# First layer's query rows in groups of four heads on 64 partitions, score tiles issued two by two

## What was changed

Layer 0's query rows are laid out anew. QB0 has, for each half c of the model width, 400 columns: four heads by 100 tokens, where a column holds one head on each 64 partitions. A tile of 128 rows is thus one matmul over 64 partitions, the tiles t and t+1 lie on different halves of the partitions, and they are issued one behind the other in tick 2 of each four. The 16 rows that are left of each of four groups form the last tile, which takes two matmuls over 128 partitions (QL0). ScalarE's exponentials of a pair move together into tick 1, and E has four buffers for two. GpSimd builds QB0 with four copies for eight, and QL0 beside it. The heads are taken in another order (QUADS0) and Wo and bv are permuted on the host to match; the products with V of a quad of heads are issued after tiles 3, 9, 11 and 12, where it was 3, 6, 9 and 12. The second layer is as it was. Left out below are buffers, masks and the permutation on the host.

```diff
+HPG = 4
+NGR = NH // HPG
+GP = HPG * HD
+GROWS = HPG * TOK
+PIECES = GROWS // P
+REST = GROWS - PIECES * P
+HALF = 2 * PIECES
+QUADS0 = [(0, 4, 1, 5), (8, 12, 9, 13), (2, 6, 10, 14), (3, 7, 11, 15)]
+QUAD0_OF = {3: 0, 9: 1, 11: 2, 12: 3}
...
-        QB0 = [sb(f"QB0_{h}", [P, (H0_COLS, H1_COLS)[h]]) for h in (0, 1)]
+        QB0, QL0 = sb("QB0", [P, KC, GROWS]), sb("QL0", [P, KC, NGR * REST])
...
-        E = [sb(f"E{n}", [P, KEYS]) for n in range(2)]
+        E = [sb(f"E{n}", [P, KEYS]) for n in range(4)]
...
+        def place_of(t):
+            return 2 * (t // HALF) + t % 2, t % HALF // 2
...
+        def ebuf(b, t):
+            return (b.par + t // 2) % 2 * 2 + t % 2
...
-            def scores0(b, t):
-                if t in (0, SEAM):
-                    pe.wait_ge(qb0_ready, b.n(KC, 2 if t else 1))
-                wait(pe, e0_ready, b.n(NT, t - 1))
-                wait(pe, s0_read, b.n(NT, t - 1))
-                scores(S0[alt(b, t)], QB0, K0[b.par], t).then_inc(s0_full, 1)
+            def scores0(b, tiles):
+                for t in tiles:
+                    if t in (0, HALF):
+                        pe.wait_ge(qb0_ready, b.n(KC, 2 if t else 1))
+                    wait(pe, e0_ready, b.n(NT, t - 1))
+                    wait(pe, s0_read, b.n(NT, t - 1))
+                for t in tiles:
+                    ps, K = S0[alt(b, t)], K0[b.par]
+                    if t == NT - 1:
+                        for c in range(KC):
+                            last = mm(ps[0:LAST_ROWS, 0:KEYS], QL0[:, c, :], K[:, c, :], start=(c == 0), stop=(c == KC - 1))
+                    else:
+                        g, piece = place_of(t)
+                        c, p0 = g // 2, g % 2 * GP
+                        last = mm(ps[0:P, 0:KEYS], QB0[p0:p0 + GP, c, piece * P:(piece + 1) * P], K[p0:p0 + GP, c, :])
+                    last.then_inc(s0_full, 1)
...
-                    weighted(b, t, C0, PT0, V0, c0_full)
+                    weighted(b, t, C0, PT0, V0, c0_full, [QUAD0_OF[t]] if t in QUAD0_OF else [], QUADS0)
...
-                    if k % 4 in (2, 3):
-                        t = 2 * (k // 4 + 1) + k % 4 - 2
+                    if k % 4 == 2:
                         if k // 4 == NG - 1:
-                            t -= 2 * NG
                             if prep:
                                 A.wait_read(pe, st, "k0b")
-                                scores0(prep, t)
-                        elif att0 and t < NT:
-                            scores0(att0, t)
+                                scores0(prep, (0, 1))
+                        elif att0:
+                            t = 2 * (k // 4 + 1)
+                            scores0(att0, range(t, min(t + 2, NT)))
...
-                wait(act, w0_ready, b.n(NT, t - 1))
-                nc.scalar.activation(E[q][0:n, :], S0[q][0:n, 0:KEYS], ACT.Exp, bias=nb0_of(t)).then_inc(e0_ready, 1)
+                wait(act, w0_ready, b.n(NT, t - 2 if t < 3 else t - 3))
+                nc.scalar.activation(E[ebuf(b, t)][0:n, :], S0[q][0:n, 0:KEYS], ACT.Exp, bias=nb0_of(t)).then_inc(e0_ready, 1)
...
-                    if k % 4 in (1, 2) and att0 and 2 * (k // 4) + k % 4 - 1 < NT:
-                        exp_all(att0, 2 * (k // 4) + k % 4 - 1)
+                    if k % 4 == 1 and att0:
+                        for t in range(k // 4 * 2, min(k // 4 * 2 + 2, NT)):
+                            exp_all(att0, t)
...
+            def by_group(c, q):
+                return nc.gpsimd.tensor_tensor(QB0[:, c, :].rearrange("p (h n) -> p h n", h=HPG), q.unsqueeze(1).to_broadcast([P, HPG, TOK]),
+                                               groupmask[:, 0:HPG].unsqueeze(2).to_broadcast([P, HPG, TOK]), ALU.mult)
+            def rest_rows(c, q):
+                m0 = HPG + c * NGR
+                return nc.gpsimd.tensor_tensor(QL0[:, c, :].rearrange("p (g r) -> p g r", g=NGR),
+                                               q[:, TOK - REST:TOK].unsqueeze(1).to_broadcast([P, NGR, REST]),
+                                               groupmask[:, m0:m0 + NGR].unsqueeze(2).to_broadcast([P, NGR, REST]), ALU.mult)
...
-                                gp.wait_ge(s0_full, att0.n(NT, (SEAM + 1, NT)[h]))
-                            by_head(QB0, h, QT[:, h, :], qb0_ready)
+                                gp.wait_ge(s0_full, att0.n(NT, (HALF, NT)[h]))
+                            if h:
+                                for c in range(KC):
+                                    rest_rows(c, QT[:, c, :])
+                            by_group(h, QT[:, h, :]).then_inc(qb0_ready, 1)
```

More of the change, by code:

```diff
@@ L128, in attention_ffn_kernel @@
         ident16 = sb("ident16", [P, P], BF16)
-        headmask = sb("headmask_sb", [P, HPC])
+        headmask, groupmask = sb("headmask_sb", [P, HPC]), sb("groupmask_sb", [P, HPG + KC * NGR])
         rope_c, rope_s = sb("rope_c_sb", [P, KEYS]), sb("rope_s_sb", [P, KEYS])
@@ L283, in alt @@
             return (b.par + t) % 2
-        EARLY = [("wq0", W["wq0"]), ("wk0", W["wk0"]), ("wv0", W["wv0"]), ("bq0", bq0), ("bk0", bk0), ("ident", ident), ("headmask", headmask)]
+        def ebuf(b, t):
+            return (b.par + t // 2) % 2 * 2 + t % 2
+        EARLY = [("wq0", W["wq0"]), ("wk0", W["wk0"]), ("wv0", W["wv0"]), ("bq0", bq0), ("bk0", bk0), ("ident", ident), ("headmask", headmask), ("groupmask", groupmask)]
         LATE = [("wo0", W["wo0"]), ("wq1", W["wq1"]), ("wk1", W["wk1"]), ("wv1", W["wv1"]),
@@ L462, in transposes, with weighted @@
                 last.then_inc(T.full, 1)
-            def weighted(b, t, C, PT, V, full):
-                for q in quads_of(t):
+            def weighted(b, t, C, PT, V, full, quads, heads):
+                for q in quads:
                     for c, (_, kn) in enumerate(KCH):
-                        for j in range(PER_Q):
-                            h = q * PER_Q + j
+                        for j, h in enumerate(heads[q]):
                             last = mm(C[j * CG:j * CG + VW, q * TOK:(q + 1) * TOK], V[b.par][0:kn, c, h, :],
@@ L511, in weighted0 @@
                 if b:
-                    if 0 in quads_of(t):
+                    if QUAD0_OF.get(t) == 0:
                         wait(pe, cx0_ready, b.n(1))
-                    if t == 0:
                         if not st.batch(1):
@@ L531, in weighted1 @@
                     T.wait_read(pe, st, ("pt1", t))
-                    weighted(b, t, C1, PT1, V1, c1_full)
+                    weighted(b, t, C1, PT1, V1, c1_full, quads_of(t), [range(q * PER_Q, (q + 1) * PER_Q) for q in range(NQ)])
             def scores1(st, t):
@@ L754, in read_weights @@
                 n = rows_of(t)
-                read(T, st, use, [(PT[:, :, t * P:t * P + n], TB[:, 0:KPAD].rearrange("p (c n) -> p c n", c=NKC)[:, :, 0:n], None)])
+                src = TB[:, 0:KPAD].rearrange("p (c n) -> p c n", c=NKC)[:, :, 0:n]
+                dst = PT[:, :, t * P:t * P + n]
+                if PT is PT0:
+                    if t == NT - 1:
+                        dst = PT[:, :, :].rearrange("p c (g r) -> p c g r", g=NGR)[:, :, :, PIECES * P:GROWS]
+                        src = src.rearrange("p c (g r) -> p c g r", g=NGR)
+                    else:
+                        g, piece = place_of(t)
+                        dst = PT[:, :, g * GROWS + piece * P:g * GROWS + (piece + 1) * P]
+                read(T, st, use, [(dst, src, None)])
             def exp_rest(b, t):
@@ L1182, in difference @@
                     T.wait_full(gp, use_step, ("pt0", t - 2))
-                nc.gpsimd.tensor_tensor(WT[q][0:n, 0:KEYS], E[q][0:n, :], ER[q][0:n, :], ALU.subtract).then_inc(w0_ready, 1)
+                nc.gpsimd.tensor_tensor(WT[q][0:n, 0:KEYS], E[ebuf(b, t)][0:n, :], ER[q][0:n, :], ALU.subtract).then_inc(w0_ready, 1)
             def step(st):
@@ L1288, in _ @@
             for q in (0, 1):
-                QB = (QB0, QB1)[q]
-                ms += [(QB[0][:, HALF0:H0_COLS], 0.0), (QB[1][:, 0:H1_PAD], 0.0),
-                       (WT[q][:, KEYS:KPAD], 0.0), (E1[q][:, KEYS:KPAD], 0.0), (V0[q][:, :, :, HD], 1.0), (V1[q][:, :, :, HD], 1.0)]
+                ms += [(WT[q][:, KEYS:KPAD], 0.0), (E1[q][:, KEYS:KPAD], 0.0), (V0[q][:, :, :, HD], 1.0), (V1[q][:, :, :, HD], 1.0)]
+            ms += [(QB1[0][:, HALF0:H0_COLS], 0.0), (QB1[1][:, 0:H1_PAD], 0.0)]
             for dst, value in ms:
@@ L1309, in _rope_tables, with _masks @@
     return np.ascontiguousarray(c), np.ascontiguousarray(s.astype(np.float32))
+def _masks():
+    import numpy as np
+    p = np.arange(P)
+    own = p[:, None] // HD % HPG == np.arange(HPG)[None]
+    last = p[:, None] // HD % HPG == PIECES
+    rest = [last & (np.arange(NGR)[None] == 2 * c + p[:, None] // GP) for c in range(KC)]
+    return np.where(np.concatenate([own] + rest, axis=1), np.float32(HD ** -0.5), np.float32(0.0)).astype(np.float32)
 def kernel(**inputs):
@@ L1318 @@
     cols = lambda v: v.reshape(KC, P).T
```

(6 more changed lines are left out.)

## The computation

```python
# layer 0 attention: 16 heads of 16, on LN(x) and ctx
scores = einsum('bhsd,bhnd->bhsn', Q, K) / sqrt(16)       # 16 x 16 heads x 100 x 361
top, idx = top_k(scores, 32); w = softmax(top)
x = x + (w @ V[idx]).reshape(B, S, 256) @ Wo.T + bo
# layer 0 ffn: 8 experts (top 2 by gate) and a shared one, relu^2, hidden 352
x = x + moe(LN(x))
# layer 1 attention: rope on Q and K, full softmax over the 361 keys
x = x + (softmax(Q1 @ K1.T / 4) @ V1).reshape(B, S, 256) @ Wo1.T
# layer 1 ffn: values and weights rounded to a grid in blocks of 32
x = x + grid(LN(x)) @ grid(W).T + b
```

## The kernel as it stood

| what | value |
|---|---|
| time, median of 3 runs | 1200.12 us (1199.69 to 1203.99) |
| the profiled execution: its own time / its span | 1199.89 us / 1198.1 us |
| granted TensorE clock over the span | 0.962 |
| TensorE matmul busy | 1016.4 us, 85% |
| VectorE busy | 1020.5 us, 85% |
| ScalarE busy / GpSimd busy | 758.8 / 759.6 us, 63% each |
| chain that ended last | TensorE 56%, VectorE 21%, issue 11%, ScalarE 6%, GpSimd 5% |

### Its profile

One profiled execution on the slowest core, in us unless ns is written; L12 is line 12 of the kernel. 1 busy time (PEld: TensorE's weight loads), 2 busy tenths in 40 slices (PEclk: granted clock), 3 DMA queues, 4 the chain that ended last, 5 costly groups with the idle time before them and its releaser, 6 DMA issues.

```text
span 1198.1 us, 26004 instructions
## 1 busy us (share of the span) xinstructions
PE 1016.4 (85%) x8388; PEld 698.1 (58%) x8388; DVE 1020.5 (85%) x3185; ACT 758.8 (63%) x1690; POOL 759.6 (63%) x1096
## 2 busy tenths in 40 slices
PE   4668788989989998988989998998989899888873
PEld 3335566666656666665656666665666666555642
DVE  3889898989899898989989898898989898996333
ACT  2655567576766667675766767575676767666641
POOL 3735654676767757675766767576776767665651
PEclk9879899999999999999999999999999999999997
DMA  6500000001000000100000000100000010000000
GB/s 205 170 2 29 17 24 23 17 14 36 14 20 29 21 17 16 34 14 23 27 21 30 14 23 15 30 20 21 29 20 18 14 36 14 7 26 8 13 8 7
DMA packets 25839, 33.83 MB, mean 28 GB/s; under 512 B 3394, under 2 KB 23146, under 8 KB 25706
## 3 DMA queue, kind: packets, MB, share of 16 engines
q1 hardware_dynamic: 25706, 32.18, 8.8%
HBM read 22.97 MB, written 1.64 MB: 21 GB/s over the span
## 4 chain that ended last, share of the span: by engine, by line
PE 56%; DVE 21%; issue 11%; ACT 6%; POOL 5%; DMA 0%; SPq 0%; POOLq 0%; DVEq 0%; another core or an unknown queue 0%; ACTq 0%
PE PA L424 16%; PE PB L424 9%; DVE V L1091 9%; PE TB L461 8%; PE S L424 7%; DVE R L1112 7%; PE C L424 5%; PE S0a L424 4%; PE S0b L424 4%; ACT XE L839 2%; POOL XN L1164 2%; DVE nb L1021 2%; PE PA L485 1%; DVE stats L927 1%; POOL rstd L1160 1%
## 5 line engine op out<-in xcount | busy, mean ns | idle before, releaser
L1112 DVE MATCH_REPLACE8 R<-V,R 128x361 f32<-128x361 f32 (+1 forms) x624 | 319.6, 520 | 0.0
L1091 DVE MAX8 V<-R 128x8 f32<-128x361 f32 (+1 forms) x624 | 301.3, 521 | 2.5
L1183 POOL TENSOR_TENSOR WT<-E,ER 128x361 f32<-128x361 f32 (+1 forms) x208 | 198.6, 956 | 131.3 <-ACT ER L762 131.3
L740 ACT ACTIVATE PT<-TB 128x384 f32<-128x384 f32 (+1 forms) x416 | 198.8, 478 | 109.8 <-PE TB L461 109.3
L424 PE MATMUL S<-K,QB 128*128 128x361 f32 (+1 forms) x424 | 166.0, 479 | 14.5 <-POOL K L1227 11.6
L1021 DVE TENSOR_REDUCE nb<-S 128x1 f32<-128x361 f32 (+1 forms) x196 | 101.9, 520 | 86.9 <-PE S L424 86.9
L461 PE MATMUL TB<-ident_sb,WT 128*128 128x128 f32 (+1 forms) x624 | 107.5, 282 | 27.1 <-POOL WT L1183 25.4
L762 ACT ACTIVATE ER<-R,nb 128x361 f32<-128x361 f32 (+1 forms) x208 | 123.0, 594 | 1.5 <-DVE R L1112 1.5
L901 ACT ACTIVATE E<-S,nb 128x361 f32<-128x361 f32 (+1 forms) x196 | 110.4, 563 | 14.8 <-DVE nb L1021 13.3
L461 PE MATMUL TB<-ident_sb,E 128*128 128x128 f32 (+1 forms) x624 | 105.2, 278 | 12.9 <-issue 5.5
L1197 POOL TENSOR_SCALAR nb<-V 128x1 f32<-128x1 f32 (+1 forms) x208 | 38.0, 192 | 119.6 <-DVE V L1091 105.2
(11 more groups left out here) (165 smaller groups left out, 2184.1 us busy)
## 6 DMA issues: line engine op xcount, KB each, us to landing
ctxT<-in_ctxT SPq DMA_DIRECT2D x32, 361.0 KB, 3.2
KS<-KP SPq DMA_DIRECT2D x32, 180.5 KB, 2.2
PT<-in_w_up SPq DMA_DIRECT2D x4, 704.0 KB, 5.8
PT<-in_w_down SPq DMA_DIRECT2D x8, 256.0 KB, 3.7
Xin<-in_x SPq DMA_DIRECT2D x16, 100.0 KB
QR<-QR SPq DMA_DIRECT2D x32, 50.0 KB, 1.8
out<-X SPq DMA_DIRECT2D x16, 100.0 KB
PT<-in_w_down SPq DMA_DIRECT2D x8, 96.0 KB, 3.9
```

The costliest lines, as they stand in the source:

```text
L740: last = nc.scalar.activation(dst, src, func if bias is None else ACT.Identity, **({} if bias is None else {"bias": bias}))
L1091: ins = nc.vector.max(out=V8[0:n, q, r, :], in_=src)
L1112: ins = nc.vector.match_replace(out=r_of(t)[0:n, :], in_to_replace=V8[0:n, q, r, :], in_values=src, imm_value=GONE)
L1183: nc.gpsimd.tensor_tensor(WT[q][0:n, 0:KEYS], E[q][0:n, :], ER[q][0:n, :], ALU.subtract).then_inc(w0_ready, 1)
```

## Measured

Change in run time: -1.6%.

| what | before | after |
|---|---|---|
| median of 6 runs | 1200.88 us (1199.69 to 1207.82) | 1182.35 us (1181.49 to 1185.82) |
| after / before, 95% interval | | 0.984 (0.9813 to 0.9867) |
| the profiled execution: its own time / its span | 1199.89 / 1198.1 us | 1185.82 / 1183.4 us |
| granted TensorE clock over the span | 0.962 | 0.958 |
| TensorE matmul busy | 1016.4 us | 985.6 us |

The account below looks back on a forecast made before the run. VectorE's work, about 64.3 us of a 69.1 us step, was the floor; about 2.9 us a step off TensorE's chain, 2.1 us passing through, over 15.5 steps gave 1200 - 33 = 1167 us. Predicted 1168 us, 8 in 10 between 1153 and 1190.

Parts of the forecast that it names:

- TensorE and VectorE are both nearly full: Steady part: TensorE busy 63.23 and VectorE 65.14 of 70 us, at the full granted clock.
- VectorE loses its time in waits for TensorE's second-layer scores: Steady part: VectorE waits for the second layer's scores 39.5 us in 600 us, 4.5 us a step.
- disjoint parts of the array overlap: Products with V: 24 instructions in 0.64 us, taken as showing that score tiles on two halves would overlap too.
- The size of the pair: Layer 0's score tiles: six pairs and the last tile cost 5.1 us a step for 8.7, so 3.6 us leave TensorE.
- its doubt: Score pairs: if the second tile starts only behind the first's second instruction, a pair costs 0.9 us; half the gain in doubt.
- What passes to the end: Whole step: of about 2.9 us off TensorE's chain, some 2.1 us get through, over 15.5 steps 33 us.
- The products with V of four heads: Layer 0's quad moved from tile 6 to tile 9: takes 0.64 us a step out of TensorE's stretch of the chain.
- The clock, which the prediction took as full: Steady part: TensorE's and VectorE's busy times were read at the full granted clock.
- The way to slower: Pairs don't overlap and early exponentials delay transposes by 0.56 us seven times a step: about 1212 us; slower given 0.05.

## Review

### Why the prediction was right in its direction and too large

The main cause of the measured gain is that the two score tiles of a pair run side by side on two halves of the array. With the same layout but the two tiles one by one, the kernel took 1225.5 us, slower than the kernel before (1.022 of it) and 43 us over the changed one. In a steady step (the work on one more batch) VectorE's waits for TensorE around the mixture of experts fell from 3.27 us to 1.71 us; 0.71 us were given back at the step's end, and the step went from 67.8 us to 66.95 us.

- That TensorE and VectorE are both nearly full, and that VectorE loses its time in waits for TensorE's second-layer scores: right. VectorE's busy time stayed (1020.5 and 1019.6 us), and the gain of a step, 0.85 us, is 1.56 us less of such waits and 0.71 us more at the step's end.
- That disjoint parts of the array overlap, inferred from the narrow products with V: right. The two tiles of a pair start within 10 ns of each other.
- The size of the pair, forecast at 0.61 us or little more (six pairs and the last tile in 5.1 us, so 0.65 us each): this term was mis-sized, and it carries the rest. A pair takes 0.80 us from start to next start, and the product ahead 0.09 us more, so about 0.89 us, and six pairs save 6 x (1.22 - 0.89) = 2.0 us; with the former tile 6, which took two products and 1.41 us (now the last tile takes two, 1.2 us for 0.61), it is some 2.2 us where 3.6 us were forecast. TensorE's busy time fell by 30.8 us in 16 batches, 1.9 us each. The prediction had named 0.9 us as its doubt, but for another reason: the second tile's instructions did not queue behind the first's. The forecast had no term for the change between 64 and 128 rows. At each change the last instruction ahead, of 361 columns, takes 0.39 to 0.40 us for 0.30 and the first behind 0.41 us for 0.30, and so it is for products of 128 rows too: in the kernel before, one of them took 0.71 us behind a transpose of 64 rows, and 0.61 us among products of 128 rows. The Trainium skill, in "TensorEngine Tiling (Array Packing)", section "Key Properties", says that a change of tiling mode drains the engine; the longer instructions on both sides of each change agree with that, and the page gives no time for it.
- What passes to the end, forecast as 2.1 us a step for 15.5 steps: measured 0.85 us in 11 steady steps, 5.1 us in the filling of the pipeline and 0.2 us in the rest. The forecast named the whole wait, 4.5 us a step, and did not part it. Only 3.27 us of it lay around the experts; the rest was the wait for the second layer's last tile behind the layer norm, 0.6 us in undisturbed steps and 1.9 us where the clock had fallen, which the change does not shorten.
- What the prediction missed: a pair in one tick (a step has 28, which fix the order of work) has to wait for both exponentials of the pair before, and stands ahead of work that others need. In tick 26 this made VectorE's wait for the last projection 1.28 us for 0.55 us. With the pair issued behind that projection the wait was 0.55 us again, and undisturbed steps took 66.55 us; the median, 1177.95 us, is not clearly lower than the changed kernel's. In tick 18 TensorE waits 0.40 us for the second exponential.
- The products with V of four heads, moved from tick 18 to behind a later tile, 0.64 us forecast: moved alone in the kernel before it brought 0.4 us a step (1192.7 us, 0.9947 of the kernel before). In the changed kernel the wait that it removes, 0.32 us, is back as 0.34 us, so it added nothing that can be seen.
- The clock, which the prediction took as full: it fell to half in 5 of 11 steady steps before the change and in 7 of 11 after. With TensorE's wait for the third layer norm filled by two unused products the kernel before took 1188.6 us (0.9922 of the unfilled one beside it) and the changed one 1172.7 us (0.9782). With the clock level the change thus brings 0.9782 / 0.9922 = 0.986, against the measured 0.984, so the clock is not where the gain went.
- The way to slower, priced at about 1212 us: tiles that don't overlap, with the exponentials moved ahead. The kernel with the tiles one by one is this case, and it took 1225.5 us; its price was too low: neither the changes between 64 and 128 rows were in it, nor the half-clock stretches in 6 of 11 steps.

What stays open: why the filling of the pipeline alone gained 5.1 us, as much as six steady steps, and what GpSimd's shorter work and the four E buffers bring, which no run changed alone.

### What to carry to other kernels

Price a product on half of the array by its neighbours, from start to next start: each change between 64 and 128 rows costs on both of its sides. A pair on two halves pays for the changes once (here 0.89 us against 2 x 0.61 us), a lone tile among products of full height pays for them alone (0.89 us against 0.61 us) and is a loss. By the same figures products of 64 rows are best put next to each other, which no run here tried. Then ask what the pair as a whole must wait for, and whose work stands behind it in the in-order list: moving the second tile forward put 0.7 us ahead of a product that the fullest engine was waiting for. And take as within reach of a change only the waits that end inside the stretch it acts on, not the sum of all waits of that kind.

### What the runs showed of the hardware

A float32 product of 128 rows over 361 columns took 0.61 us from start to next start among its like, at full clock. At a change between 64 and 128 rows, in either direction, the second instruction of such a product, of 64 or 128 rows, took 0.39 to 0.40 us for 0.30 ahead of the change, and the first one 0.41 us for 0.30 behind it. So a tile of 64 rows between products of 128 rows took 0.80 us, and 0.71 us where a transpose of 64 rows followed; a product of 128 rows behind a transpose of 64 rows took 0.71 us. Two tiles of 64 rows on two halves took 0.80 us together.

A wait of 1.5 us of TensorE at nearly full load was followed, in 7 of 11 steps, by a fall of the clock from 2.4 to 1.2 GHz for some 3.4 us, 1.5 to 2.2 us after it had taken up work again. (In the kernel before, behind waits of 1.6 to 1.9 us, the fall came between 0.3 us before the end of the wait and 1.1 us after it.) With two products of 0.6 us in that wait (TensorE then waited 0.29 us) it fell in none of 11, and the kernel took 1172.7 us for 1182.4 us (0.978 and 0.984 of the kernel before) by work that nothing uses. The wait is not enough by itself: in the kernel with the first pair behind the last projection it was 1.5 us too, and the clock fell in 2 of 11 steps. The Trainium skill, in "TensorE: Matmul & The Clock Gate", section "Why this matters for your kernels", gives gaps of some 3 us as those to avoid; here a fall followed gaps of 1.5 us, so the measurement decides against that figure for this kernel. In the kernel with the tiles one by one, 6 of 11 steps had twice the length at half clock, from 1.0 to 1.1 us after a wait of 1.03 us, and such a step was 2.7 us longer; the changed kernel had a wait of 1.02 us at the same place in its steps, and no fall behind it.
